# Units on TensorE moved between steps, values computed by layers and not by images, text exponentials and the image branch reordered

## What was changed

Where units stand, how the values are split, and the order on ScalarE and VectorE.

The keys of layers 1 and 2 move from steps t % 4 == 2 to steps t % 4 == 3, ahead of the product. The values are made in two units of two layers each, for all three images (places of a head in a group of three), where there was one unit for two images of all layers and one for the third. The first stands after the output projection, and the gram matrix after the turning back. The first gram wave stands ahead of the exponents in both of its steps, and the waves take the banks in the order 3, 0, 1, 2, the first of which has two heads. ScalarE does three of the four text exponentials ahead of the values' evacuation and one at the step's end. VectorE's norms move to the step of the last layer, the image branch with them, and the residual of the last layer's output stands behind the results. `VU` is new. The diff, without empty lines and most of its context:

```diff
 VL = TRI * UC
+VU = 2 * (VN + TRI * D)
...
         return 0, (t + 4) // 8
-    if t % 8 == 2:
-        return 1, (t - 2) // 8
-    if t % 8 == 6:
-        return 2, (t - 6) // 8
+    if t % 8 == 3:
+        return 1, (t - 3) // 8
+    if t % 8 == 7:
+        return 2, (t - 7) // 8
     if t % 8 == 0:
...
                 if k is None:
+                    pe.wait_ge(k_evac, raised(k, e_keys, t))
                     pe.wait_ge(six_evac, raised(k, e_six, t))
-                    pe.wait_ge(k_evac, raised(k, e_keys, t))
...
+            def values_unit(b, u):
+                w = wv[:, :].rearrange("p (l k a n) -> p l k a n", l=L, k=2, a=2)[:, 2 * u:2 * u + 2]
+                third = w.rearrange("p l k a (g i d) -> p l k a g i d", g=TRI, i=2)
+                for kt in range(2):
+                    pe.matmul(ps_k[0:T, 0:2 * VN].rearrange("p (l n) -> p l n", l=2), cx(b, kt, 0, T),
+                              w[:, :, 0, kt, :], start=kt == 0, stop=kt == 1)
+                for kt in range(2):
+                    ins = pe.matmul(ps_k[0:T, 2 * VN:VU].rearrange("p (l g d) -> p l g d", l=2, g=TRI),
+                                    cx(b, kt, 0, T), third[:, :, 1, kt, :, 1, :], start=kt == 0, stop=kt == 1)
+                return ins
...
-                b = values_batch(t)
-                units_done(k, t - 1)
-                w = wv[:, :].rearrange("p (l k a n) -> p l k a n", l=L, k=2, a=2)
-                for kt in range(2):
-                    ins = pe.matmul(ps_k[0:T, 0:L * VN].rearrange("p (l n) -> p l n", l=L), cx(b, kt, 0, T),
-                                    w[:, :, 0, kt, :], start=kt == 0, stop=kt == 1)
-                ins.then_inc(v_psum, 1)
+                if e_keys(t):
+                    pe.wait_ge(k_evac, raised(k, e_keys, t))
+                else:
+                    units_done(k, t - 1)
+                values_unit(values_batch(t), 0).then_inc(v_psum, 1)
...
-                b = values_batch(t)
                 pe.wait_ge(va_evac, raised(k, e_values, t))
-                w = wv[:, :].rearrange("p (l k a g i d) -> p l k a g i d", l=L, k=2, a=2, g=TRI, i=2)
-                for kt in range(2):
-                    ins = pe.matmul(ps_k[0:T, 0:L * TRI * D].rearrange("p (l g d) -> p l g d", l=L, g=TRI),
-                                    cx(b, kt, 0, T), w[:, :, 1, kt, :, 1, :], start=kt == 0, stop=kt == 1)
-                ins.then_inc(vb_psum, 1)
+                values_unit(values_batch(t), 1).then_inc(vb_psum, 1)
...
                     units_done(k, t - 1)
-                at = L * TRI * D
+                at = VU
                 for kt in range(2):
...
                 c = wave_step(t)
-                z = 2 * (t % 4 - 1) + i
+                z = BANKS[2 * (t % 4 - 1) + i]
                 b = batch(c)
...
                     pe.wait_ge(p_ready, raised(k, exists, c, per=4))
-                    if e_keys(t):
-                        pe.wait_ge(k_evac, raised(k, e_keys, t))
-                    else:
-                        units_done(k, t - 1)
+                    units_done(k, t - 1)
                 else:
...
                     turn_out(k, t)
-                if e_values(t):
-                    values(k, t)
+                if e_keys(t) and t % 4 == 3:
+                    keys(k, t)
                 if exists(t - 2):
...
                         project_rest(k, t, 1)
-                if e_gram(t):
-                    image(k, t)
-                if e_waves(t) and t % 4 == 1:
+                if e_values(t):
+                    values(k, t)
+                if e_waves(t):
                     gram_wave(k, t, 0)
-                if e_keys(t) and t % 4 == 2:
-                    keys(k, t)
                 if e_six(t):
...
                     second(k, t - 1)
-                if e_waves(t) and t % 4 == 2:
-                    gram_wave(k, t, 0)
                 if exists(t - 2):
...
                     keys(k, t)
+                if e_gram(t):
+                    image(k, t)
                 if e_values(t):
...
                     act.wait_ge(v_ready[(b - 1) % NC], loads(k, b - 1, NC, per=4))
-                for i in range(2):
-                    ins = act.activation(v_img[i][:, :].rearrange("p (g u) -> p g u", u=UC)[:, :, i * D:(i + 1) * D],
-                                         ps_k[0:T, 0:L * VN].rearrange("p (g u) -> p g u", u=2 * D)
-                                         [:, :, i * D:(i + 1) * D], ACT.Copy)
-                ins.then_inc(va_evac, 1)
+                values_out(0).then_inc(va_evac, 1)
+            def values_out(u):
+                for i in range(GH):
+                    to = v_img[i][:, 2 * u * VL:2 * (u + 1) * VL].rearrange("p (g u) -> p g u", u=UC)
+                    if i < 2:
+                        source = ps_k[0:T, 0:2 * VN].rearrange("p (g u) -> p g u", u=2 * D)[:, :, i * D:(i + 1) * D]
+                    else:
+                        source = ps_k[0:T, 2 * VN:VU].rearrange("p (g u) -> p g u", u=D)
+                    ins = act.activation(to[:, :, i * D:(i + 1) * D], source, ACT.Copy)
+                return ins
...
                     act.wait_ge(g_psum, raised(k, e_gram, t))
-                act.activation(v_img[2][:, :].rearrange("p (g u) -> p g u", u=UC)[:, :, 2 * D:3 * D],
-                               ps_k[0:T, 0:L * TRI * D].rearrange("p (g u) -> p g u", u=D), ACT.Copy)\
-                   .then_inc(vb_evac, 1)
+                values_out(1).then_inc(vb_evac, 1)
...
                     queries(k, t + 1)
+                if ip(t - 6):
+                    image_exp(k, t - 6)
+                if e_keys(t) and t % 4 == 3:
+                    keys(k, t)
+                if ip(t):
+                    text_exps(k, t, 0)
+                if exists(t - 2):
+                    products(k, t - 2)
+                if ip(t):
+                    for i in range(1, 3):
+                        text_exps(k, t, i)
                 if e_values(t):
                     values(k, t)
-                if exists(t - 2):
-                    products(k, t - 2)
-                if e_keys(t) and t % 4 == 2:
-                    keys(k, t)
                 if e_six(t):
...
                     tops(k, t)
-                if ip(t):
+                if exists(t - 1):
                     for i in range(4):
-                        text_exps(k, t, i)
-                for i in range(2):
-                    if exists(t - 1):
-                        exps(k, t - 1, i)
-                if ip(t - 6):
-                    image_exp(k, t - 6)
-                for i in range(2, 4):
-                    if exists(t - 1):
                         exps(k, t - 1, i)
...
                     values_rest(k, t)
+                if ip(t):
+                    text_exps(k, t, 3)
...
                     dve.wait_ge(g_ready[(b - 1) % NX], loads(k, b - 1, NX, per=4))
-                at = L * TRI * D
+                at = VU
                 dve.tensor_tensor(g_img[:, T:2 * T], ps_k[0:T, at:at + T], mask_g[:, :], ALU.mult)
...
                 c = wave_step(t)
-                z = 2 * (t % 4 - 1) + i
+                z = BANKS[2 * (t % 4 - 1) + i]
                 lo, hi = BH * z, BH * z + heads_in(z)
...
                             less_top(k, t, i)
-                if e_waves(t) and t % 4 == 1:
-                    weigh(k, t, 0)
-                if ip(t - 5):
-                    norms(k, t - 5)
-                    image_branch(k, t - 5, 1, 8)
-                if ip(t - 6):
-                    image_branch(k, t - 6, 16, 19)
-                if out(t):
-                    new_x(k, t)
-                if e_waves(t) and t % 4 == 2:
-                    weigh(k, t, 0)
                 if ip(t - 6):
...
                     image_weights(k, t - 6)
+                if e_waves(t):
+                    weigh(k, t, 0)
+                if ip(t - 4):
+                    norms(k, t - 4)
+                    image_branch(k, t - 4, 1, 3)
+                if ip(t - 5):
+                    image_branch(k, t - 5, 3, 8)
+                if out(t) and not ip(out_step(t)):
+                    new_x(k, t)
+                if ip(t - 5):
+                    image_branch(k, t - 5, 8, 12)
                 if exists(t - 2):
                     results(k, t - 2)
+                if out(t) and ip(out_step(t)):
+                    new_x(k, t)
                 if e_waves(t):
...
                 if ip(t - 5):
-                    image_branch(k, t - 5, 8, 16)
+                    image_branch(k, t - 5, 12, 19)
                 if e_gram(t):
```

## The program it belongs to

```python
# layers 0 to 2, for inputs of these layers' token counts
out = softmax(q @ k.T * scale) @ v            # per head, over 77 tokens
x = x + out @ Wo + bias
# the last layer
scores_t = q @ k_t.T * scale                  # 73 text tokens
probs_t = softmax(scores_t)
text_out = probs_t @ v_t
scores_ip = q @ k_ip.T * scale                # 4 image tokens
qsem = l2norm(probs_t @ text_ehs)             # per head, 256 channels
sem = qsem @ l2norm(ip_ehs).T
probs_ip = softmax(scores_ip + 0.5 * sem) * spatial_mask
x = x + (text_out + probs_ip @ v_ip) @ W_out + b_out
```

## Baseline

| what | value |
|---|---|
| time, median of 3 runs | 2267.15 us (2257.15 to 2268.57) |
| profiled execution: its own time, its span | 2264.95 us, 2263.2 us |
| TensorE busy (granted clock 0.97 of full speed) | 2086.4 us, 92% |
| VectorE, ScalarE, GpSimd busy | 1481.7 us 65%, 1075.1 us 48%, 458.7 us 20% |
| chain that ended last | PE 78%, SPq 8%, DVE 5%, issue 4% |
| units of a cycle on TensorE's chain: keys, a gram group (L839, L844), image, values, rest of the values | 0.99, 0.27 + 0.21, 0.28, 1.50, 0.76 us |
| new residual on VectorE (L1282, L1284) | 0.35 + 0.36 us |
| norms on VectorE (L1177) | 0.91 us |
| subtraction by VectorE to text exponentials on ScalarE (L1035) | 1.70 us for four |

### Profiler output for the unedited kernel

One profiled execution on the slowest core, in us unless ns is written; L12 is line 12 of the kernel. 1 busy time (PEld: TensorE's weight loads), 2 busy tenths in 40 slices (PEclk: granted clock), 3 DMA queues, 4 the chain that ended last, 5 costly groups with the idle time before them and its releaser, 6 DMA issues.

```text
span 2263.2 us, 75842 instructions
## 1 busy us (share of the span) xinstructions
PE 2086.4 (92%) x26394; PEld 1697.5 (75%) x26394; DVE 1481.7 (65%) x4449; ACT 1075.1 (48%) x2733; POOL 458.7 (20%) x870
## 2 busy tenths in 40 slices
PE   2699999999999999999999999999999999999975
PEld 1567877887787788778778877887887788778764
DVE  3236776777677676767767766776676677667654
ACT  0245554455445455544545554554554455555431
POOL 0112122212212221221222122122212222222110
PEclk9889999999999999999999999999999999999975
DMA  3111111211111121112111111211211121111000
GB/s 82 49 43 50 52 43 42 52 50 39 47 52 44 41 52 51 38 46 52 45 41 52 52 38 47 53 44 40 52 52 38 47 53 44 39 53 38 22 10 5
DMA packets 108576, 101.31 MB, mean 45 GB/s; under 512 B 42240, under 2 KB 84952, under 8 KB 108184
## 3 DMA queue, kind: packets, MB, share of 16 engines
q1 hardware_dynamic: 104556, 92.88, 15.1%
q10 hardware_dynamic: 3628, 3.33, 0.6%
HBM read 34.13 MB, written 5.41 MB: 17 GB/s over the span
## 4 chain that ended last, share of the span: by engine, by line
PE 78%; SPq 8%; DVE 5%; issue 4%; DMA 2%; ACT 2%; ACTq 1%; DVEq 0%; POOLq 0%; POOL 0%
PE ps_s L738 11%; PE ps_c L816 10%; PE ps_s L771 8%; PE ps_c L886 6%; PE ps_k L839 6%; PE ps_k L644 5%; PE ps_q L717 5%; PE ps_c L875 4%; PE ps_k L670 4%; PE ps_s L788 4%; PE ps_k L844 4%; SPq L584 3%; PE ps_c L891 3%; PE ps_c L852 2%; SPq L577 2%
## 5 line engine op out<-in xcount | busy, mean ns | idle before, releaser
L1131 DVE TENSOR_REDUCE top<-ps_s 128x6 f32<-128x462 f32 (+3 forms) x1024 | 511.3, 546 | 88.2 <-PE ps_s L738 84.3
L1027 ACT ACTIVATE p_t<-ps_s 116x512 f32<-116x512 f32 (+1 forms) x768 | 372.9, 545 | 48.9 <-PE ps_s L771 46.9
L738 PE MATMUL ps_s<-k_blocks,q_sb 32*128 32x231 f32 (+1 forms) x3584 | 347.8, 384 | 20.3 <-issue 18.5
L816 PE MATMUL ps_c<-p_t,v_rows 116*27 116x128 f32 (+1 forms) x7168 | 288.7, 284 | 14.8 <-DMA v_rows<-v_img 12.3
L738 PEld LDWEIGHTS ps_s<-k_blocks,q_sb 32*128 32x128 f32 x3584 | 229.9, 185 | 84.9 <-issue 31.3
L816 PEld LDWEIGHTS ps_c<-p_t,v_rows 116*27 116x27 f32 (+1 forms) x7168 | 214.1, 108 | 86.5 <-issue 49.3
L1055 ACT ACTIVATE o_t<-ps_c 128x256 f32<-128x256 f32 x256 | 98.1, 383 | 368.3 <-PE ps_c L875 302.7
L1354 POOL TENSOR_TENSOR k_blocks<-k_sb,mask_k 128x231 f32<-128x231 f32 x384 | 211.8, 573 | 267.6 <-PE ps_s L771 252.5
L771 PE MATMUL ps_s<-q_sb,k_blocks 32*116 32x128 f32 (+1 forms) x5376 | 223.8, 283 | 27.7 <-DMA q_sb<-top_t 15.0
L839 PE MATMUL ps_k<-gram,p_t 116*128 116x154 f32 x896 | 210.6, 317 | 41.6 <-DVE weighted L1171 41.6
L771 PEld LDWEIGHTS ps_s<-q_sb,k_blocks 32*116 32x116 f32 (+1 forms) x5376 | 186.3, 175 | 63.7 <-issue 52.0
(11 more groups left out here) (118 smaller groups left out, 3595.3 us busy)
## 6 DMA issues: line engine op xcount, KB each, us to landing
v_rows<-v_img SPq DMA_DIRECT2D x128, 227.4 KB
context<-in_ctx SPq DMA_DIRECT2D x64, 336.0 KB, 3.0
q_sb<-top_t SPq DMA_DIRECT2D x576, 6.0 KB
v_rows<-v_img SPq DMA_DIRECT2D x64, 115.2 KB
v_rows<-v_img SPq DMA_DIRECT2D x64, 112.2 KB
v_rep<-v_dram SPq DMA_DIRECT2D x64, 50.0 KB
q_sb<-top_t SPq DMA_DIRECT2D x192, 2.0 KB
gram<-g_img SPq DMA_DIRECT2D x64, 46.3 KB
```

What stands on the lines that cost most here:

```text
L738: ins = pe.matmul(ps_s[:, z * 512 + j * GT:z * 512 + j * GT + n], q_sb[c % 3][lo:lo + QUAD, j * S:(j + 1) * S], k_blocks[c % 3][lo:lo + QU ...
L816: ins = pe.matmul(ps_c[t % 2][32 * (g % 4):32 * (g % 4) + UC, g // 4 * S:(g // 4 + 1) * S], v_rows[b % NC][0:n, v:v + UC], p_t[c % 3][0:n, ...
L1027: act.activation(to, source, ACT.Exp, scale=SCALE).then_inc(p_ready, 1)
L1131: dve.tensor_reduce(top[c % 2][:, z * BH:z * BH + m], s.rearrange("p (h t) -> p h t", t=T)[:, :, 0:n], AX.X, ALU.max).then_inc(s_top, 1)
```

## Forecast, written ahead of the run

The prediction took TensorE, busy 92% of the span, as waiting little within a cycle; 2267 - 41 + 16 + 13 + 2 = 2257 us, likeliest 2255 us, range 2232 to 2280.

## Measured

The kernel now needs 2.5% less time.

| | before | changed |
|---|---|---|
| time, median of 4 runs | 2267.53 us (2257.15 to 2268.57) | 2207.96 us (2204.03 to 2211.44) |
| ratio | 1 | 0.9751, 95% interval 0.9731 to 0.9771 |
| span of the profiled execution | 2263.2 us | 2205.8 us |
| TensorE busy, granted clock | 2086.4 us, 0.97 | 2044.7 us, 0.971 |

The account below looks back on a forecast made before the run.

Parts of the forecast that it names:

- The wait for the weighing: TensorE's second gram wave waiting on VectorE's `weighted`, 41.6 us over 68 times: covered, giving back about 41 us.
- Shorter cover between two transposes of the maxima: Step ahead loses one group of gram matmuls, 0.48 us less cover for the maxima's landing: costs 16 us.
- VectorE's chain of maxima and subtractions: Last layer: chain starts 0.6 us later, TensorE 0.3 us later, against 0.15 us before the exponents: costs 13 us.
- Neither the norms nor the exponentials would be on the path: Norms (0.91 us) fall into 1.4 us of VectorE idling; neither they nor the exponentials are on the path.
- Twice as many matmuls for the values: On TensorE, values take twice as many matmuls over as many columns: costs 2 us.

Follow-up runs that it names:

- that rearrangement alone: Kernel before, in steps t % 4 == 2 keys ahead of product, first gram wave ahead of exponents, weighed before new residual: 2241.54 us.

## Afterwards

### Why the change gave five times what was forecast

The main cause: TensorE waited in four places of the cycle, not in one, and two of them stood inside the scores' matmuls, where the profile counts them as busy. A step begins with scores, and these overwrite the banks that hold the exponents of the step before; ScalarE must have made the exponentials from a bank first. The last of its four exponentials ends 2.7 to 2.9 us after TensorE began the exponents (mean over the cycles, steps t % 4 of 1 to 3, in the kernel before and in the changed one). What TensorE does from the start of the exponents to the first of the next scores is the cover for that time.

In the kernel before the cover was too short. In 38 of 45 steps t % 4 == 0 and in all 46 steps t % 4 == 2 between 400 and 1900 us of its trace, the fifth matmul of the scores starts 0.05 us after the last exponential ends. The change lengthens the cover in the step that begins the last layer from 2.21 to 2.87 us (medians), and the exponentials there end 2.74 us and no longer 2.91 us after the exponents began. The scores that follow take 1.03 us and no longer 1.63. In steps t % 4 == 2 they take 1.21 us for 1.51, and still wait. The wait for the weighing goes (0.71 us a cycle). Over 64 cycles these three are 38, 19 and 45 us. Given back are 28 us at the landing of the maxima (0.43 us a cycle) and 14 us in the scores of steps t % 4 == 3 (0.22 us). That leaves 60 us, and 59.6 us were measured.

The kernel before shows the wait in the step that begins a last layer, first on ScalarE and then in TensorE's weight loads, which stop between two banks of the scores:

```profile
1015.08 1.70 ACT L1035 ACTIVATE probs<-probs 128x146 f32<-128x146 f32 x4
1016.68 1.83 ACT L1027 ACTIVATE p_t<-ps_s 116x256 f32<-116x256 f32 x4
```

```profile
1017.81 0.55 PEld L738 LDWEIGHTS ps_s<-k_blocks,q_sb 32*128 32x128 f32 x4 [0.32 <-POOL k_blocks L1354]
1018.56 0.31 PEld L738 LDWEIGHTS ps_s<-k_blocks,q_sb 32*128 32x128 f32 x8 [0.19 <-ACT p_t L1027]
```

TensorE's list of waits for the whole span has little of it (us in total, times, longest us):

```profile
PE ps_s L738 <- ACT p_t L1027: 1.9, 3, 0.8
```

The exponentials end at 1018.51 and the weights of the next bank are loaded at 1018.56; the profile names 0.19 us of it as a wait, though these scores took 1.72 us from their first matmul to the next unit's, for 0.99 where nothing is waited for. In the changed kernel three text exponentials are done before the values are evacuated, and TensorE has the gram matrix (0.27 us) and 1.24 us of values behind the turning back, where it had 0.85 us of values (each from start to start):

```profile
1033.18 0.57 ACT L996 ACTIVATE v_img<-ps_k 77x112 f32<-77x112 f32 x3 [0.53 <-PE ps_k L673]
1033.77 1.96 ACT L1031 ACTIVATE p_t<-ps_s 116x256 f32<-116x256 f32 x4
```

```profile
1035.86 0.67 PE L743 MATMUL ps_s<-k_blocks,q_sb 32*128 32x231 f32 x8
```

The exponentials end at 1035.73, 0.13 us ahead of the scores.

Step by step:

- The wait for the weighing would give back 41 us. The wait went as forecast, from 41.6 to 3.1 us. Its worth was mis-sized: with that rearrangement alone the kernel took 2241.54 us, 25 us less than before. The scores behind it took 1.85 us for 0.99, because the wait had been cover for the exponentials. In the whole change the second wave of steps t % 4 == 2 is larger by one group, and the scores behind it take 1.21 us.
- Shorter cover between two transposes of the maxima would cost 16 us. Right in kind, and too small: the visible wait for the landing grew by 25.5 us, and with the gram matrix's four copies issued behind the maxima the kernel took 2157.96 us, 50 us less than the changed one. From the transpose in steps t % 4 == 0 to the exponents in steps t % 4 == 2 the median was 15.72 us before, 15.62 us in the changed kernel and 15.06 us with the copies behind: SyncE's order of issue is what now ends that stretch.
- VectorE's chain of maxima and subtractions would start later, use up a margin of 0.15 us and cost 13 us. Failed, in three places. The 0.15 us was no margin: in the kernel before the exponents start 0.15 us after the last subtraction in every cycle between 400 and 1900 us, and so they do in the changed kernel with the keys taken out of that step again, where TensorE waits 42.0 us in all for the subtractions. So TensorE already waited there, though briefly: the gram matrix ahead of the exponents took 0.38 us from start to start, for 0.27. With the change the chain starts 1.03 us behind the first score, where it was 0.83 us, a delay of 0.2 and not of 0.6 us; and TensorE reaches the exponents 5.86 us after its first score, where it was 5.24 us, 0.6 us later and not 0.3. The subtractions now end 0.56 us ahead. Taking the keys out again brings that wait back, while the landing wait falls to 12.6 us and the time (2204.62 us) stays: the keys' place is a trade of one wait for another.
- Neither the norms nor the exponentials would be on the path. This is the step that made the sum wrong: it held no term for the scores' wait for the exponentials, whose shortening is worth 38 us in steps t % 4 == 0 and 19 us in steps t % 4 == 2. TensorE's list of waits hardly shows it: 1.9 us of scores waiting for ScalarE in the whole span. That ScalarE is on the path of the new arrangement was shown by putting its old order into the changed kernel: 2280.34 us, 72 us more. The exponentials then end 4.0 us after the exponents begin, and the scores behind take 1.75 us. The part about the norms nearly holds: with the old image branch the kernel took 2215.84 us, 8 us more, at the edge of what the intervals tell apart, and its cycle was as long as the changed kernel's.
- Twice as many matmuls for the values would cost 2 us. Not tested by itself, but about right: the values take 2.47 us of a cycle for 2.45 us (medians from start to start), 1 us in all.

What the parts are worth: the waves' places 25 us, their banks' order 9 us more (within the intervals), and the arrangement of the last layer's step with ScalarE's order and the image branch the remaining 25 us. How these 25 us divide between the split values, the gram matrix's place and ScalarE's order was not separated by a run. By the trace, the longer cover gives 0.66 us in that step and the earlier end of the exponentials 0.17 us. They may not divide: on the new arrangement ScalarE's old order costs 72 us, more than the whole gain.

The Trainium skill, in "Perfetto Trace Analysis", section "Identifying Performance Opportunities", says that the matmul busy share is no good measure of how near TensorE is to its limit, since pipelined instructions look smaller in the trace. This case agrees that the share is no good measure: it went from 92% to 93%, and to 94% with the gram matrix's copies issued last, while the time went from 2267 to 2208 and to 2158 us. Here waits inside a group of matmuls also counted as busy.

The Trainium skill, in "DMA: Bandwidth & Descriptors", section "Issuing engines are not separate DMA queues", calls the sequencer's time to initiate a DMA usually small relative to the DMA. Here it isn't: four issues of maxima of at most 6 KB take 3.1 us, 0.7 to 0.8 us each, and the last lands 1.7 us after its own issue began, about 1.0 us after it ended, so the measurement decides. Issuing part of them from another engine was not tried.

### What to carry to other kernels

Where one engine's program order holds several small units between a long producer and the next write to its buffers, size them as cover: add up from the start of the producing matmuls what stands until the first overwrite, compare it with the time at which the reader ends, and move units from places with slack. A wait that goes away may have covered another, so compare starts of the same unit across cycles and not only the list of waits. When TensorE's waits shrink, look at how many small DMAs stand in the queue ahead of the one that it needs: their order was worth 50 us here, nearly as much as the whole change.

### What was not expected of the hardware

A wait between matmuls of one group is inside the group's busy time: the scores' 3584 matmuls were 347.8 us busy before and 306.4 us after with the same columns, at the same granted clock (0.97 and 0.971). Issuing one copy between tiles on SyncE's queue took 0.65 to 0.84 us in most cases, at 2 KB as at 115 and 227 KB; one copy of the gram matrix, of 23.5 KB, took 1.6 us. So the twelve issues from the first of one layer's maxima to the first of the next layer's took 10.4 us.
